# Causal attention with 48-row stacked fp32r scores, sums from a column of ones, and division after the heads are turned

### What is the reference?

```python
B, T, D, H = (2, 256, 256, 16); DH = 16        # default sizes; here 4 sequences of 256 tokens
Q = X @ Wq.T; K = X @ Wk.T; V = X @ Wv.T       # X: layer norm of x, scaled and shifted
Qr = _rope(Qh, cos, sin); Kr = _rope(Kh, cos, sin)
scores = einsum('bhqd,bhkd->bhqk', Qr, Kr) * DH ** -0.5
scores = where(causal, finfo.min, scores)
pattern = softmax(scores, axis=-1)
heads = einsum('bhqk,bhkd->bqhd', pattern, Vh).reshape(b, t, d)
return heads @ Wo.T                            # then x = x + ga * (this)
```

### What does the change do?

The arena of the first half is closed before attention, and new tensors are laid out. After the rotary turn, q and k are each split into a high part (rounded to fp32r by ScalarE) and a low part (VectorE), and for every head three parts of 16 are stacked, high, high, low for q and high, low, high for k, so that one fp32r matmul of 48 rows sums the three products; two heads share a transpose, which makes sixteen transposes per tile instead of eight. The copies of the transposed q carry the factor -1/4, so VectorE takes a minimum that ScalarE uses as the bias without further scaling. A unit is two steps of two banks, and scores are issued two steps ahead. Column 16 of v is 1, so the product with v also gives the sum; the exponentials are no longer summed by ScalarE, and GpSimd no longer divides. After a tile's last step its heads are copied out, transposed back to token rows, multiplied there by the reciprocal of the sum, transposed again, split and multiplied by Wo without padding.

The added lines, with the lines they replace left out (they stand in the kernel above):

```diff
...
+        attention = ctx.enter_context(ExitStack())
...
+        v_sb = take(NT, AH, 32)
...
         prob_sb = take(4, 512)
+        prob_t = take(4, 512)
+        ot_sb = take(512)
+        o_n = take(AH, DH)
+        mn = take(4, 4)
+        rr = take(AH)
+        otmp = take(D)
+        QK3 = 64
+        qk3 = arena2[:, prob_at:prob_at + 2 * 2 * AH * QK3].rearrange("p (i s h d) -> p i s h d", i=2, s=2, h=AH)
...
+        w_t = takeh(4, 2, KD, D)
+        att_t = takeh(2, KD, P)
+        q_t = takeh(8, NT * P)
+        r_a, r_b = (h[:, 2 * i:2 * i + 2].rearrange("p a (h d) -> p (a h) d", d=DH) for i in range(2))
+        qk_f = [h[:, 4 + 2 * i:6 + 2 * i].rearrange("p s (h d) -> p s h d", d=DH) for i in range(2)]
...
+        pairs = [(b, qt, js, rp) for b in range(B) for qt, js in ((0, (0, 1, 2, 3)), (1, (0, 1)), (1, (2, 3))) for rp in range(2)]
+        NW = len(pairs)
+        def ended(w):
+            return 2 * (w // 6) + (w % 6 == 5) if 0 <= w < NW and w % 6 in (1, 5) else None
+        def by_act(w, i):
+            return i == 0 or w % 2 == 1
...
+                def qk_transposes(t):
+                    pe.wait_ge(dve_lo, 2 * (t + 1))
+                    for c in range(4):
+                        s_ = c // 2
+                        if t:
+                            (pe.wait_ge(act_qk, 3 * (t - 1) + c + 1) if c < 3 else pe.wait_ge(dve_kt, t))
+                        for j in range(4):
+                            b2 = 4 * (c % 2) + j
+                            last = nc.tensor.transpose(bank[4 + c][:, j * P:(j + 1) * P],
+                                                       qk3[:, t % 2, s_, 2 * b2:2 * b2 + 2, :].rearrange("p a b -> p (a b)"),
+                                                       ident)
+                        last.then_inc(pe_qk, 1)
+                pe.wait_ge(pool_res, 2 * NT + 3)
+                for t in range(NT):
+                    qkv(t)
                     if t:
                         qk_transposes(t - 1)
                 qk_transposes(NT - 1)
...
+                def scores(w):
+                    b, qt, js, rp = pairs[w]
                     nk = P * (qt + 1)
...
+                    if w == 0:
+                        pe.wait_ge(act_qk, 3 * NT)
+                        pe.wait_ge(dve_kt, NT)
+                        pe.wait_ge(dve_qk, 4 * NT)
                         pe.wait_ge(act_v, NT)
...
+                    for i in range(2):
+                        r = 2 * rp + i
+                        if w >= 2:
+                            pe.wait_ge(act_p, 2 * (w - 2) + i + 1)
+                        rows = slice(64 * i, 64 * i + 3 * DH)
                         for i_, j in enumerate(js):
...
+                            last = nc.tensor.matmul(bank[2 * (w % 2) + i][:, i_ * nk:(i_ + 1) * nk],
+                                                    q_t[rows, 2 * j + r // 2, (2 * b + qt) * P:(2 * b + qt + 1) * P],
+                                                    k_t[rows, 2 * j + r // 2, 2 * b * P:2 * b * P + nk],
                                                     start=True, stop=True)
                         last.then_inc(pe_s, 1)
...
+                def turn(w):
+                    for i in range(2):
+                        pe.wait_ge(act_p, 2 * w + i + 1)
+                        if w:
+                            wait_turned(pe, w - 1, i)
+                        for blk in range(4):
+                            last = nc.tensor.transpose(bank[4 + i][:, blk * P:(blk + 1) * P],
+                                                       prob_sb[:, 2 * (w % 2) + i, blk * P:(blk + 1) * P], ident)
                         last.then_inc(pe_pt, 1)
...
+                def values(w):
+                    b, qt, js, rp = pairs[w]
+                    t = 2 * b + qt
+                    if w % 6 in (0, 2) and t:
+                        pe.wait_ge(act_ot, t)
+                    for i in range(2):
+                        r = 2 * rp + i
+                        wait_turned(pe, w, i)
                         for i_, j in enumerate(js):
...
                             for kb in range(qt + 1):
                                 blk = i_ * (qt + 1) + kb
                                 last = nc.tensor.matmul(bank[6][32 * r:32 * r + 32, j * P:(j + 1) * P],
...
+                                                        v_sb[:, 2 * b + kb, 4 * j + r, :],
+                                                        prob_t[:, 2 * (w % 2) + i, blk * P:(blk + 1) * P],
                                                         start=kb == 0, stop=kb == qt)
                     last.then_inc(pe_pv, 1)
+                def heads_back(t):
+                    pe.wait_ge(act_ot, t + 1)
+                    if t:
+                        pe.wait_ge(dve_x, 2 * t - 1)
+                    for j in range(4):
+                        last = nc.tensor.transpose(bank[7][:, j * P:(j + 1) * P], ot_sb[:, j * P:(j + 1) * P], ident)
+                    last.then_inc(pe_tail, 1)
+                def heads_turn(t):
+                    pe.wait_ge(dve_on, 2 * (t + 1))
+                    o2 = o_n.rearrange("p h d -> p (h d)")
+                    for k in range(KD):
+                        last = nc.tensor.transpose(bank[7][:, k * P:(k + 1) * P], o2[:, k * P:(k + 1) * P], ident)
+                    last.then_inc(pe_tail, 1)
                 def project(t):
                     pe.wait_ge(dve_at, t + 1)
...
+                    for k in range(KD):
+                        last = mm3(bank[7][:, D:2 * D], (att_t[:, 0, k, :], att_t[:, 1, k, :]),
+                                   (w_t[:, 3, 0, k, :], w_t[:, 3, 1, k, :]), k == 0, k == KD - 1)
+                    last.then_inc(pe_tail, 1)
                 scores(0)
...
+                scores(1)
+                for w in range(NW + 3):
+                    if w < NW:
+                        turn(w)
+                    if w + 2 < NW:
+                        scores(w + 2)
+                    if ended(w - 3) is not None:
+                        project(ended(w - 3))
+                    if ended(w - 2) is not None:
+                        heads_back(ended(w - 2))
+                    if 0 < w <= NW:
+                        values(w - 1)
+                    if ended(w - 2) is not None:
+                        heads_turn(ended(w - 2))
...
                 norm_pool(pool, 2)
...
+                nc.gpsimd.memset(qk3[:, :, :, :, 3 * DH:QK3], 0.0).then_inc(pool_res, 1)
+                nc.gpsimd.memset(v_sb[:, :, :, DH:DH + 1], 1.0).then_inc(pool_res, 1)
+                nc.gpsimd.memset(v_sb[:, :, :, DH + 1:32], 0.0).then_inc(pool_res, 1)
...
                 def qk_copies(t):
...
+                    for c in range(3):
+                        act.wait_ge(pe_qk, 4 * t + c + 1)
+                        src = bank[4 + c][:, :].rearrange("p (j q) -> p j q", j=4)
+                        dst = (q_t if c < 2 else k_t)[:, 4 * (c % 2):4 * (c % 2) + 4, t * P:(t + 1) * P]
+                        if c < 2:
+                            nc.scalar.activation(dst, src, ACT.Copy, scale=-DH ** -0.5).then_inc(act_qk, 1)
+                        else:
+                            nc.scalar.copy(dst, src).then_inc(act_qk, 1)
                 for t in range(NT):
                     act.wait_ge(pe_qkv, t + 1)
                     nc.scalar.copy(v_sb[:, t, :, 0:DH], bank[2 + t % 2][:, 0:D].rearrange("p (h d) -> p h d", d=DH)).then_inc(act_v, 1)
+                    act.wait_ge(dve_qk, 4 * (t + 1))
+                    if t >= 2:
+                        act.wait_ge(pe_qk, 4 * (t - 1))
+                    for s_ in range(2):
+                        both = qk3[:, t % 2, s_, :, 0:4 * DH].rearrange("p h (c d) -> p c h d", d=DH)
+                        nc.scalar.copy(both[:, 0:2 + s_:1 + s_].bitcast(F32R),
+                                       bc(qk_f[t % 2][:, s_].unsqueeze(1), [P, 2, AH, DH])).then_inc(act_hi, 1)
                     if t:
                         qk_copies(t - 1)
                 qk_copies(NT - 1)
...
+                def exps(w, i):
+                    b, qt, js, rp = pairs[w]
+                    nk, s_ = P * (qt + 1), 2 * (w % 2) + i
+                    act.wait_ge(dve_mn, 2 * (2 * w + i + 1))
+                    if w >= 2:
+                        act.wait_ge(pe_pt, 2 * (w - 2) + i + 1)
+                    for i_ in range(len(js)):
+                        last = nc.scalar.activation(prob_sb[:, s_, i_ * nk:(i_ + 1) * nk], bank[s_][:, i_ * nk:(i_ + 1) * nk],
+                                                    ACT.Exp, bias=mn[:, s_, i_:i_ + 1], scale=-1.0)
+                    last.then_inc(act_p, 1)
+                def turned(w, i):
+                    act.wait_ge(pe_pt, 2 * w + i + 1)
+                    if w >= 2:
+                        act.wait_ge(pe_pv, w - 1)
+                    nc.scalar.copy(prob_t[:, 2 * (w % 2) + i], bank[4 + i][:, :]).then_inc(act_pt, 1)
+                def heads_out(t):
```

(141 more changed lines are left out.)

186 lines of the change are left out of this document (37 added, 149 removed).

### Where does the old version spend its time?

How to read it: one execution, slowest core, us unless ns; L and a number is a source line. 1 busy time by engine, 2 the same in 40 slices (tenths; PEclk the granted TensorE clock), 3 DMA queues, 4 the chain that set the end, 5 groups by cost and what they waited for, 6 DMA issues and landing times. The chain is left out here.

```text
span 1267.4 us, 19334 instructions
## 1 busy us (share of the span) xinstructions
PE 1089.2 (86%) x6881; PEld 898.3 (71%) x6881; DVE 778.6 (61%) x1747; ACT 658.7 (52%) x1297; POOL 425.6 (34%) x386
## 2 busy tenths in 40 slices
PE   4479999999999999999998387924999997799997
PEld 1367888878788787887886265823877676588885
DVE  3876777767766767767765630126656656655555
ACT  3248777777777677686675331303444543521221
POOL 4314236354354444444344504045032322200001
PEclk9689999999999999999999598965877877899999
DMA  7220002010020100100000812723000000600001
GB/s 267 84 80 25 29 4 64 6 61 6 4 63 6 62 5 16 52 6 22 4 6 1 206 54 96 212 79 130 1 1 1 2 1 1 192 1 1 1 1 34
DMA packets 57371, 59.62 MB, mean 47 GB/s; under 512 B 5417, under 2 KB 49165, under 8 KB 57276
## 3 DMA queue, kind: packets, MB, share of 16 engines
q1 hardware_dynamic: 55739, 54.32, 14.3%
q0 software_dynamic: 1536, 4.07, 1.0%
HBM read 50.06 MB, written 8.44 MB: 46 GB/s over the span
## 5 line engine op out<-in xcount | busy, mean ns | idle before, releaser
L192 PE MATMUL bank<-hT_hi,halves 128*128 128x256 f32 (+3 forms) x820 | 273.4, 333 | 16.6 <-DVEq L863 9.6
L858 DVE SCALAR_TENSOR_TENSOR arena<-bank,arena 128x255 f32<-128x255 f32 (+2 forms) x576 | 232.9, 476 | 73.4 <-ACT arena L724 73.3
L194 PE MATMUL bank<-hT_hi,halves 128*128 128x256 f32 (+3 forms) x820 | 253.7, 309 | 0.0
L193 PE MATMUL bank<-hT_lo,halves 128*128 128x256 f32 (+3 forms) x820 | 253.4, 309 | 0.0
L192 PEld LDWEIGHTS bank<-hT_hi,halves 128*128 128x128 f32 (+2 forms) x820 | 154.3, 188 | 39.3 <-issue 17.5
L744 ACT ACTIVATE bank<-bank 128x512 f32<-128x512 f32 x192 | 108.5, 583 | 106.7 <-PE bank L620 106.2
L193 PEld LDWEIGHTS bank<-hT_lo,halves 128*128 128x128 f32 (+2 forms) x820 | 154.6, 188 | 11.8 <-issue 1.6
L194 PEld LDWEIGHTS bank<-hT_hi,halves 128*128 128x128 f32 (+2 forms) x820 | 154.1, 188 | 11.1 <-issue 2.1
L872 DVE TENSOR_TENSOR arena<-bank,arena 128x512 f32<-128x512 f32 x192 | 126.6, 687 | 24.0 <-ACT bank L744 16.5
L649 PE MATMUL bank<-arena 128*128 128x256 f32 x512 | 123.0, 384 | 6.3 <-POOL arena L816 6.3
L724 ACT ACTIVATE arena<-bank,arena 128x256 f32<-128x256 f32 x192 | 98.1, 563 | 57.3 <-PE bank L194 55.6
(11 more groups left out here) (262 smaller groups left out, 2000.8 us busy)
## 6 DMA issues: line engine op xcount, KB each, us to landing
arena<-in_L_attn_Wx SPq DMA_DIRECT2D x8, 512.0 KB, 3.6
arena<-in_L_attn_Wz SPq DMA_DIRECT2D x8, 512.0 KB, 5.2
arena<-in_L_attn_Wout SPq DMA_DIRECT2D x8, 512.0 KB, 4.1
mod<-mod_rows SPq DMA_DIRECT2D x4, 1024.0 KB, 5.4
arena<-in_L_wmod SPq DMA_DIRECT2D x2, 1536.0 KB, 10.2
arena<-in_L_ffn_w_gate SPq DMA_DIRECT2D x8, 352.0 KB
arena<-in_L_ffn_w_up SPq DMA_DIRECT2D x8, 352.0 KB
arena<-in_L_ffn_w_down SPq DMA_DIRECT2D x8, 352.0 KB
```

The costliest lines, as they stand in the source:

```text
L192: nc.tensor.matmul(out, left[0], right[0], start=first, stop=False)
L193: nc.tensor.matmul(out, left[0], right[1], start=False, stop=False)
L194: return nc.tensor.matmul(out, left[1], right[0], start=False, stop=last)
L858: nc.vector.scalar_tensor_tensor(out=acc[:, p_, m % 2, sh:], in0=pair_of(i, p_)[:, (m % 2) * S:(m % 2 + 1) * S - sh], scalar=conv_w[:, ct, ...
```

### How fast was the old version?

| what | value |
|---|---|
| median of three runs | 1276.69 us (1270.47 to 1277.27) |
| the profiled execution, its own time | 1269.22 us |
| its span in the trace | 1267.4 us |
| PE busy | 1089.2 us, 86% of the span |
| VectorE (DVE) busy | 778.6 us, 61% |
| ScalarE (ACT) busy | 658.7 us, 52% |
| GpSimd (POOL) busy | 425.6 us, 34% |
| mean granted TensorE clock | 0.909 |
| first and last rotary product (887.7 and 909.2 us) | projections |
| first and last exponential (915.5 and 1063.8 us) | attention units |
| square root of the next layer norm | 1077.4 us |

### Did it help?

The kernel now needs 5.1% less time.

The kernel after takes 1209.72 us (median of four runs; 1208.0 to 1211.28) against 1276.86 us of the kernel before (four runs; 1270.47 to 1277.27), a ratio of 0.9485 (95% interval 0.945 to 0.952): 67 us less, where 30 were forecast.

What follows compares the result with a forecast made beforehand. The prediction took attention to be bound by a loop in which PE's turns wait for GpSimd's division. From 1277 us, attention saves 42, projections lose 13 and Wo's padding saves 1: 1247 us, range 1226 to 1266.

Steps and rivals of the forecast that it cites:

- Attention is a loop of waits, not a matter of PE's busy time: Second layer's attention: bound by a loop of 12.7 us per unit, with PE busy 35 of 38 us at clock 0.77.
- The wait that binds is GpSimd's division, ahead of the turns: Attention units: the four turns wait for GpSimd's division, which waits for exponentials and reciprocals; 12.7 us per unit.
- One fp32r pass takes a quarter of the fp32 scores: Attention scores: fp32 takes 45.9 us of PE in the 139 us view; one fp32r pass should take about a quarter.
- The term for the scores in a step: PE's work in each new attention step: scores put at 0.5 to 0.9 us, beside 8 turns, values and tail.
- A step of two banks takes 4.6 us: Attention after the change: each half-unit step takes 4.6 us, so 24 steps are 110 us.
- The forecast of VectorE: New attention step: two masks and reductions 2.4 us, copies about 0.4, tail about 0.9; 3.8 us with waits.
- the forecast of 3.3 us for PE at full clock: New attention step: turns, scores, values and tail take PE 3.3 us at full clock, near 6 at the low one.
- Filling and draining take 14 us: Attention's ends: 14 us beside the 110 us of 24 steps, making 124 us instead of 166.
- The projections lose 13 us: Projections with rotary turn: a tile goes from 3.1 to about 4.7 us by VectorE's row; eight tiles lose some 13 us.
- The strongest way to the other side: a less busy PE keeps the low clock: Attention: low clock makes a step 6 us, attention 158 us, the kernel about 1281 us; chance of slower overall 0.06.
- what attention saves: Second layer's attention: 124 us instead of 166, a saving of 42 us.
- Wo's padding: Multiplication by Wo: removing its padding is worth about 1 us.

### Why the direction was right and the size wrong

The time fell from 1276.86 to 1209.72 us. The main cause is that PE, VectorE and ScalarE now work on different steps of attention at the same time, which they did far less before. Attention, from its first score to the next layer norm, fell from 165.2 to 96.0 us; the projections ahead of it grew by 10.5 us. Two runs, each with the instructions of PE of the kernel it was made from, show the cause from both sides. With only the order of ScalarE's and VectorE's instructions interleaved in the kernel before, attention took 136.1 us, 29 less. With the scores made one step ahead instead of two in the kernel after, it took 123.3 us, 27 more. In the kernel before, the two engines waited 76 us in sum for PE's turns, and PE then for their exponentials; in the kernel after no kind of wait comes to more than 6 us in total.

What the overlap changed for PE differs between the two runs. With the order alone, PE's idle time did not fall but grew, from 15.0 to 23.3 us; the same 928 instructions took 112.8 us instead of 150.2. The mean granted clock rose from 0.74 to 0.86, and the scores of the units with 256 keys came together instead of mostly bank by bank: sixteen score instructions took 1.17 us where four took 1.12 us, both at clock 1.00. How the 29 us divide between clock and scores was not measured apart. With one step of lead taken away it was mostly waiting: PE was idle 25.4 us instead of 6.6.

Point by point:

- *Attention is a loop of waits, not a matter of PE's busy time.* Right. PE looked busy for 35 of 38 us before, but at a granted clock of 0.77, and the interleaved order alone made it do 274 instructions in 38 us instead of 225. Part of the busy time was scores that came bank by bank: all scores took PE 57.5 us before and 30.5 us with the order changed.
- *The wait that binds is GpSimd's division, ahead of the turns.* Wrong; it was inferred from the program, and no row showed it. In the kernel before PE waited 6 us for the division, and ScalarE and VectorE 76 us for the turns. With the division alone taken away the ratio was 0.9991 (0.9964 to 1.0018): no gain that can be told from none. The step that failed here is the naming of the wait. The direction came out right all the same because the sum was made from the work of a step and not from that wait.
- *One fp32r pass takes a quarter of the fp32 scores.* Too much in the kernel after: at full clock, two banks of scores took 0.50 us in one pass and 1.14 us in fp32, a ratio of 2.3. It depends on the shape. In the layout of the kernel before, with its order changed and at full clock, a unit with 128 keys took 0.70 us in one pass and 2.82 us in fp32, a ratio of 4.0, and a unit with 256 keys 0.52 and 1.17 us, again 2.3. The Trainium skill, page "FP8 and Floating Point Precision", section "TensorE Precision Notes", gives true fp32 four passes; by the times, the units with 128 keys agree with that and the others do not. The term for the scores in a step, 0.5 to 0.9 us, was right: 0.50 us with 256 keys and 0.67 us with 128. Alone in the kernel before, the pass brought 13 us of the stretch; undone in the kernel after it cost 14; on top of the better order it brought 5, so PE's work counts where PE is what the others wait for.
- *A step of two banks takes 4.6 us, taken between 3.3 us of PE at full clock and 6 at the low one.* This is the term that was mis-sized most. From first turn to last turn the kernel after needs 83.7 us for 23 steps, 3.64 us each. The forecast of VectorE, 3.8 us with its waits, was close to that; the forecast of 3.3 us for PE at full clock too, if a little low. What failed was to add 0.8 us to the longer of them, as if the clock would stay in between and stalls remain; no row was given for it. With the work two steps ahead, PE was busy 57.95 of 58 us from 950 to 1008 us and its clock was 1.00. 24 steps times 0.96 us are 23 of the 28 us by which attention was over-estimated (124 forecast against 96.0 us).
- *Filling and draining take 14 us.* 96.0 - 83.7 = 12.3 us; nearly right.
- *The projections lose 13 us.* They lost 10.5: a tile took 4.1 us, which was the forecast for PE with sixteen transposes, not 4.7, which was the sum of VectorE's row. VectorE's wait for ScalarE was there, 0.69 us a tile.
- *The strongest way to the other side: a less busy PE keeps the low clock.* It did not come about: the order of two other engines moved the clock in the units from 0.77 to 0.89, and in the kernel after it was 1.00 from 950 to 1008 us. The Trainium skill, page "TensorE: Matmul & The Clock Gate", section "Loop structure matters more than you think", says that "whether your matmuls stay warm is determined by your loop nest". The traces agree as far as the nest is taken to include the streams of the other engines: PE's own instructions and their order were the same at 0.77 and at 0.89.

The sum was therefore wrong by 37 us (1247 forecast, 1209.7 measured): 27 on what attention saves (42 forecast, 69.2 measured), 2.5 on the projections, 1 in what lies ahead of them (2.2 less, against 1 forecast for Wo's padding), and some 6 because the profiled executions lay below the medians, by 7.6 us before and 1.5 us after.

Does the lead explain everything? No. With order, fp32r pass and no division in the kernel before, attention took 130.3 us, still 34 more than after. One step of lead accounts for 27 us in the kernel after. VectorE also had less to do: 80.5 us of work in the stretch instead of 102.5, since the scaling of maxima (8.1 us), the reciprocals for every bank (8.0) and slow additions (4.2) are gone and half of its copies of turned probabilities (8.3) went to ScalarE, against some new work at the end of a tile. How the 34 us divide between the shorter units and this lighter work was not measured apart.

Taking the division away was worth something only with the steps two ahead: in the kernel before with order and fp32r pass changed it brought 0.4 us (130.7 to 130.3). With row sums, reciprocals and GpSimd's division put back into the kernel after, attention took 108.9 us, 13 more. With each reciprocal one place later in VectorE's stream, behind the next maxima instead of ahead of them, it took 137.0 us: the place cost twice as much as the work.

### What carries over to other kernels?

Where two engines alternate in waiting for a third, read the list of waits for both sides before naming the culprit, and try the order first: interleaving the next unit's work with this one's copies was worth 29 us in the kernel before with the work left as it was, and the second step of lead 27 us in the kernel after. Cutting work on a chain that is not the longest gives nothing alone (the division: 0 us) and something in another pipeline (13 us with its sums and reciprocals), so changes of this kind are not summed one by one. In an in-order stream ask of each instruction what it stands behind: one reciprocal behind the wrong maximum cost 28 us.

### What did the runs show of the hardware?

The busy share hides the clock. The mean of 0.77 in the units of the kernel before is a mixture of two levels: the granted clock was 1.00 from 957.2 to 960.5 us, where PE did scores with gaps between the banks, and 0.50 (1.2 of 2.4 GHz) from 962.6 to 966.4 us, where it did the turns behind them. Sixteen turns from 962.56 us took 3.93 us at that level, and eight from 956.99 us in the kernel after took 1.09 us at 1.00: 0.25 and 0.14 us for each of the same transposes. PE counts as busy in both.

It also hides how many matmuls run at a time. In units with 256 keys, four score instructions of one bank, whose 16 rows lie in one block of 32 partitions, took 1.12 us; sixteen of four banks, in four such blocks, took 1.17 us when they came together, at the same clock of 1.00.

VectorE's addition of the residual (128x256 from two SBUF tensors) took 1.05 us in the kernel before while GpSimd multiplied (its row runs from 945.40 us for 2.23 us):

```profile
945.40 2.23 POOL L1574 TENSOR_TENSOR arena<-arena 128x512 f32<-128x512 f32 x2 [0.28 <-DVE arena L1687]
...
946.86 1.05 DVE L1727 TENSOR_TENSOR x<-x,arena 128x256 f32<-128x256 f32 x1
```

With the division taken out of the same kernel it took 0.42 us:

```profile
972.95 0.42 DVE L1719 TENSOR_TENSOR x<-x,arena 128x256 f32<-128x256 f32 x1
```

The Trainium skill, page "GPSIMD Engine Reference", section "1. Specifications", says that GpSimd shares its SBUF interfaces with VectorE and that they contend when VectorE reads two SBUF inputs; both rows agree. It did not set the time: the two kernels were equally fast.
